# A one-step delay in the attention query stage and interleaved layer norms at the token-tile seams of a linear-attention plus ternary-FFN layer

**Profiler page.** One profiled execution on the slowest core, in us unless ns is written; L12 is line 12 of the kernel. 1 busy time (PEld: TensorE's weight loads), 2 busy tenths in 40 slices (PEclk: granted clock), 3 DMA queues, 4 the chain that ended last, 5 costly groups with the idle time before them and its releaser, 6 DMA issues.

```text
span 5076.4 us, 42351 instructions; the slowest of 8 cores (5042.0 to 5076.4 us)
## 1 busy us (share of the span) xinstructions
PE 3062.4 (60%) x11722; PEld 1222.2 (24%) x11722; DVE 1804.4 (36%) x3251; ACT 1001.2 (20%) x1409; POOL 495.9 (10%) x774
## 2 busy tenths in 40 slices
PE   2344444454776665355554333437999489949996
PEld 0111111111222222022221111112444134413442
DVE  0122222222333333588786666662012400250023
ACT  1566664443221001000000000001100111001100
POOL 1000000000000111033332222220000000000000
PEclk9677776676787888588887666768999799969998
DMA  9545554322011334266664444443443334434443
GB/s 169 155 152 152 151 157 107 84 75 67 13 23 34 100 101 120 58 190 190 190 192 134 149 136 134 134 131 124 140 163 125 129 134 156 154 108 137 154 150 108
DMA packets 215230, 644.61 MB, mean 127 GB/s; under 512 B 30674, under 2 KB 34770, under 8 KB 202708
## 3 DMA queue, kind: packets, MB, share of 16 engines
q1 hardware_dynamic: 161716, 486.66, 31.5%
q0 software_dynamic: 53280, 155.24, 11.0%
HBM read 578.87 MB, written 100.66 MB: 134 GB/s over the span
## 4 chain that ended last, share of the span: by engine, by line
PE 35%; DVE 25%; DMA 21%; ACT 10%; issue 7%; DVEq 1%; POOL 1%; ACTq 0%; SPq 0%; POOLq 0%
PE PB L784 16%; PE PB L736 10%; DMA arnE<-w 7%; DVE arnC L675 6%; PE PB L432 6%; DMA arnE<-xt 5%; DVE arnE L667 5%; DVE arnE L672 4%; DMA arnC<-w1q 4%; ACT arnE L263 3%; ACT arnE L268 3%; DMA w1q<-arnC 2%; PE PB L407 2%; DVEq L99 1%; DVE arnE L439 1%
## 5 line engine op out<-in xcount | busy, mean ns | idle before, releaser
L736 PE MATMUL PB<-arnB,arnC 128*128 128x512 bf16 x4096 | 1000.8, 403 | 493.1 <-DVE arnC L675 270.4
L784 PE MATMUL PB<-arnA,arnC 128*128 128x512 bf16 x4096 | 957.5, 399 | 430.7 <-DVE arnC L675 430.7
L736 PEld LDWEIGHTS PB<-arnB,arnC 128*128 128x128 bf16 x4096 | 406.5, 102 | 1091.8 <-issue 701.7
L784 PEld LDWEIGHTS PB<-arnA,arnC 128*128 128x128 bf16 x4096 | 414.7, 102 | 973.0 <-issue 536.8
L793 DVE TENSOR_SCALAR arnE<-PB,b_sb 128x512 f32<-128x512 f32 x64 | 48.0, 751 | 1408.7 <-PE PB L784 1408.7
L744 ACT ACTIVATE arnA<-PB,b_sb 128x512 bf16<-128x512 f32 x256 | 176.5, 689 | 1082.5 <-PE PB L736 1082.5
L675 DVE SCALAR_TENSOR_TENSOR arnC<-arnE 128x512 bf16<-128x512 f32 x512 | 354.5, 692 | 94.0 <-DMA w1q<-arnC 27.5
L545 PE MATMUL PB<-arnB,arnC 128*128 128x512 bf16 x1024 | 274.8, 432 | 134.1 <-DVE arnE L560 133.9
L432 PE MATMUL PB<-arnA,arnC 128*128 128x512 bf16 x1024 | 338.8, 505 | 17.4 <-DVE arnE L442 9.2
L263 ACT ACTIVATE arnE<-arnE 128x1024 f32<-128x1024 f32 x256 | 270.7, 1057 | 235.7 <-DMA arnE<-w 178.6
L806 ACT ACTIVATE arnE<-arnB 128x512 f32<-128x512 f32 x64 | 40.4, 632 | 1353.9 <-DVE arnB L797 1353.9
(11 more groups left out here) (144 smaller groups left out, 1819.9 us busy)
## 6 DMA issues: line engine op xcount, KB each, us to landing
arnE<-w SPq DMA_DIRECT2D x256, 512.0 KB, 3.6
arnE<-w SPq DMA_DIRECT2D x512, 256.0 KB, 3.5
arnC<-w1q SPq DMA_DIRECT2D x192, 512.0 KB, 3.4
arnC<-w2q SPq DMA_DIRECT2D x96, 1024.0 KB, 5.0
w1q<-arnC POOLq DMA_DIRECT2D x256, 128.0 KB, 3.7
w2q<-arnC POOLq DMA_DIRECT2D x256, 128.0 KB, 2.6
arnE<-xt POOLq DMA_DIRECT2D x64, 256.0 KB, 3.7
y1s<-arnE POOLq DMA_DIRECT2D x64, 256.0 KB, 2.4
```

The lines of the kernel that those rows point to most:

```text
L736: e.matmul(o, l, r, start=s, stop=z),
L784: e.matmul(o, l, r, start=s, stop=z),
```

**Old kernel.**

| | us |
|---|---|
| device time, median of 3 (5071.91 to 5079.17) | 5073.29 |
| the profiled execution: its own time / span of its slowest core | 5077.98 / 5076.4 |
| TensorE matmul busy (60% of the span) | 3062.4 |
| VectorE busy (36%) | 1804.4 |
| ScalarE busy (20%) | 1001.2 |
| query projection matmuls (L432), first to last start | 778.6 to 1567.7 |
| 32 matmuls 128x512 bf16 in a dense stretch of L736 (at 4016.79) | 7.07 |
| median from issue to landing, 256 KB load `arnE<-w` | 3.5 |
| median from issue to landing, 256 KB store `y1s<-arnE` | 2.4 |

**Computes.**

```python
# attention (16 query heads, 4 key/value heads, head size 128)
q, k, v = x @ Wq.T + bq, x @ Wk.T + bk, x @ Wv.T + bv
sq, sk  = elu(q) + 1, elu(k) + 1
kv      = einsum('bhsd,bhse->bhde', sk, v)          # sums over all 4096 tokens
qkv     = einsum('bhsd,bhde->bhse', sq, kv)
norm    = einsum('bhsd,bhd->bhs', sq, sk.sum(axis=2))
attn    = (qkv / (norm + 1e-6)) @ Wo.T
x = layernorm(x + attn)
# FFN; w1, w2 quantised to -1, 0, 1 by a threshold of 0.7 * mean|w|
h = gelu(x @ w1_q.T + b1)
x = layernorm(x + h @ w2_q.T + b2)                  # 2048 -> 8192 -> 2048
```

**Change tried.** Three parts. In the query stage `emit_qkv` is split: the matmuls with `kv` and the norm row and ScalarE's two operations stay, while the broadcast matmul and VectorE's copy and product go to `emit_qkv_B`, which is emitted one step later, behind the next 16 projection matmuls; the two PSUM tiles involved are doubled. In the FFN the addition of the bias `b2` goes from VectorE to ScalarE. LN1 of chunk `dc` of the next token tile is emitted directly behind LN2 of chunk `dc` of this tile, where before it followed behind all 16 chunks of LN2; it uses another scratch slice. The other edits are tokens of the quantisation that are passed in another form.

```diff
--- before.py
+++ after.py
@@ -370,7 +370,9 @@
         return Gap[:, (ic % 2) * 2048 + t * 512: (ic % 2) * 2048 + (t + 1) * 512]
 
     q_free = [None, None]
-    qkv_free = nrm_free = rbc_free = None
+    qkv_free = [None, None]
+    nrm_free = [None, None]
+    rbc_free = None
     attnT_tok = [None] * 16
     qkv_last_mm = [None] * 16
     sq_toks = [[None] * NT for _ in range(16)]
@@ -378,32 +380,15 @@
     last_q_mm = [None] * 16
     thr_done = None
 
-    def emit_qkv(ic, t):
-        nonlocal qkv_free, nrm_free, rbc_free
-        kvh = ic // 4
-        kv_l = kvsb.ap()[:, kvh * 129: kvh * 129 + 128]
-        ks_l = kvsb.ap()[:, kvh * 129 + 128: kvh * 129 + 129]
-        sq_t = sq_tile(ic, t)
-        tqkv = p.op("tensor", lambda e, o=PB[2].ap(), l=kv_l, r=sq_t:
-                    e.matmul(o, l, r, start=True, stop=True),
-                    waits=[sq_toks[ic][t], t_kv_ev, qkv_free], inc=sT)
-        tnrm = p.op("tensor", lambda e, o=PB[3].ap()[0:1, :], l=ks_l, r=sq_t:
-                    e.matmul(o, l, r, start=True, stop=True),
-                    waits=[nrm_free], inc=sT)
-        qkv_last_mm[ic] = tnrm
-        j = (ic * NT + t) % 2
-        u_r, r_r = row(0 + j), row(2 + j)
-        tu = p.op("scalar", lambda e, o=u_r, a=PB[3].ap()[0:1, :],
-                  b=c_eps_at.ap():
-                  e.activation(o, a, AF.Ln, bias=b),
-                  waits=[tnrm, uro[j], st_["c_eps_at"],
-                         t_bkr if ic == 0 else None,
-                         t_bvr if ic == 0 else None], inc=sC)
-        nrm_free = tu
-        tr = p.op("scalar", lambda e, o=r_r, a=u_r, s2=c_none.ap():
-                  e.activation(o, a, AF.Exp, scale=s2),
-                  waits=[st_["c_none"]], inc=sC)
-        tbc = p.op("tensor", lambda e, o=PB[4].ap(), l=ones_k1.ap(), r=r_r:
+    qkv_pend = []
+
+    def emit_qkv_B():
+        nonlocal rbc_free
+        if not qkv_pend:
+            return
+        ic, t, qp, j, tqkv, tr = qkv_pend.pop(0)
+        tbc = p.op("tensor", lambda e, o=PB[4].ap(), l=ones_k1.ap(),
+                   r=row(2 + j):
                    e.matmul(o, l, r, start=True, stop=True),
                    waits=[tr, rbc_free], inc=sT)
         uro[j] = tbc
@@ -413,11 +398,42 @@
         tdv = p.op("vector",
                    lambda e,
                    o=Bbf[:, ic * 2048 + t * 512: ic * 2048 + (t + 1) * 512],
-                   a=PB[2].ap(), b=Esl(0):
+                   a=PB[2 if qp == 0 else 5].ap(), b=Esl(0):
                    e.tensor_mul(o, a, b), waits=[tqkv], inc=sV)
-        qkv_free = tdv
+        qkv_free[qp] = tdv
         if t == NT - 1:
             attnT_tok[ic] = tdv
+
+    def emit_qkv(ic, t):
+        kvh = ic // 4
+        kv_l = kvsb.ap()[:, kvh * 129: kvh * 129 + 128]
+        ks_l = kvsb.ap()[:, kvh * 129 + 128: kvh * 129 + 129]
+        sq_t = sq_tile(ic, t)
+        qp = (ic * NT + t) % 2
+        tqkv = p.op("tensor", lambda e, o=PB[2 if qp == 0 else 5].ap(),
+                    l=kv_l, r=sq_t:
+                    e.matmul(o, l, r, start=True, stop=True),
+                    waits=[sq_toks[ic][t], t_kv_ev, qkv_free[qp]], inc=sT)
+        tnrm = p.op("tensor",
+                    lambda e, o=PB[3 if qp == 0 else 6].ap()[0:1, :],
+                    l=ks_l, r=sq_t:
+                    e.matmul(o, l, r, start=True, stop=True),
+                    waits=[nrm_free[qp]], inc=sT)
+        qkv_last_mm[ic] = tnrm
+        j = (ic * NT + t) % 2
+        u_r, r_r = row(0 + j), row(2 + j)
+        tu = p.op("scalar", lambda e, o=u_r,
+                  a=PB[3 if qp == 0 else 6].ap()[0:1, :],
+                  b=c_eps_at.ap():
+                  e.activation(o, a, AF.Ln, bias=b),
+                  waits=[tnrm, uro[j], st_["c_eps_at"],
+                         t_bkr if ic == 0 else None,
+                         t_bvr if ic == 0 else None], inc=sC)
+        nrm_free[qp] = tu
+        tr = p.op("scalar", lambda e, o=r_r, a=u_r, s2=c_none.ap():
+                  e.activation(o, a, AF.Exp, scale=s2),
+                  waits=[st_["c_none"]], inc=sC)
+        qkv_pend.append((ic, t, qp, j, tqkv, tr))
 
     for ic in range(16):
         for t in range(NT):
@@ -447,6 +463,7 @@
             m4_ = p.op("vector", lambda e, o=sq_tile(ic, t), a=Esl(1), b=Esl(2):
                        e.tensor_add(o, a, b), waits=[m3_], inc=sV)
             sq_toks[ic][t] = m4_
+            emit_qkv_B()
             if ic >= 1:
                 emit_qkv(ic - 1, t)
         last_q_mm[ic] = tq
@@ -544,7 +563,9 @@
                            s=(icc == 0), z=(icc == 15):
                            e.matmul(o, l, r, start=s, stop=z),
                            waits=[wo_tok[dc], attnT_tok[icc], wo_free[par],
-                                  thr_done if (dc == 0 and t == 0) else None],
+                                  thr_done if (dc == 0 and t == 0) else None,
+                                  attnT_tok[15] if (dc == 0 and t < 2)
+                                  else None],
                            inc=sT if icc == 15 else None)
             wo_mm_done = two
             xs = (dc * NT + t) % 2
...
+    def emit_ln1_dc(t, dc):
+        x1d = Bfap[:, dc * 512:(dc + 1) * 512]
+        x1b = Bbf[:, 16384 + dc * 512: 16384 + (dc + 1) * 512]
+        tld = dma("sync", x1d, y1s[t, dc],
+                  waits=[y1_wr[t][dc], x1_free[dc],
+                         wo_mm_done if t == 0 else None])
+        ta1 = p.op("vector", lambda e, o=Esl(1), a=x1d, b=Abc1(t):
+                   e.tensor_mul(o, a, b),
+                   waits=[tld, ab_done[t],
+                          y_free[0] if (t == 0 and dc == 0) else None,
+                          y_free[1] if (t == 0 and dc == 0) else None,
+                          ln1tmp_free[0] if (t > 0 and dc == 0) else None],
+                   inc=sV)
+        ta2 = p.op("vector", lambda e, o=x1d, a=Esl(1), b=Bbc1(t):
+                   e.tensor_add(o, a, b), inc=sV)
+        x1_ready[dc] = ta2
+        x1bf_ready[dc] = p.op("vector", lambda e, o=x1b, a=x1d:
+                              e.tensor_copy(o, a), inc=sV)
+
+    ln1tmp_free = [None]
+    ytmp_free = None
     for t in range(NT):
-        for dc in range(DC):
-            x1d = Bfap[:, dc * 512:(dc + 1) * 512]
-            x1b = Bbf[:, 16384 + dc * 512: 16384 + (dc + 1) * 512]
-            tld = dma("sync", x1d, y1s[t, dc],
-                      waits=[y1_wr[t][dc], x1_free[dc],
-                             wo_mm_done if t == 0 else None])
-            ta1 = p.op("vector", lambda e, o=Esl(0), a=x1d, b=Abc1(t):
-                       e.tensor_mul(o, a, b),
-                       waits=[tld, ab_done[t],
-                              y_free[0] if (t == 0 and dc == 0) else None,
-                              y_free[1] if (t == 0 and dc == 0) else None],
-                       inc=sV)
-            ta2 = p.op("vector", lambda e, o=x1d, a=Esl(0), b=Bbc1(t):
-                       e.tensor_add(o, a, b), inc=sV)
-            x1_ready[dc] = ta2
-            x1bf_ready[dc] = p.op("vector", lambda e, o=x1b, a=x1d:
-                                  e.tensor_copy(o, a), inc=sV)
+        for dc in (range(DC) if t == 0 else []):
+            emit_ln1_dc(t, dc)
...
             x1d = Bfap[:, dc * 512:(dc + 1) * 512]
-            tv1 = p.op("vector", lambda e, o=Esl(0), a=PB[2 + par].ap(),
+            tv1 = p.op("scalar", lambda e, o=Esl(0), a=PB[2 + par].ap(),
                        b=b2_sb.ap()[:, dc:dc + 1]:
-                       e.tensor_scalar(o, a, b, None, ALU.add),
-                       waits=[tmm, t_b2], inc=sV)
+                       e.activation(o, a, AF.Identity, bias=b),
+                       waits=[tmm, t_b2, ytmp_free], inc=sC)
             out_free[par] = tv1
             tv2 = p.op("vector", lambda e, o=x1d, a=Esl(0), b=x1d:
-                       e.tensor_add(o, a, b), waits=[x1_ready[dc]], inc=sV)
+                       e.tensor_add(o, a, b), waits=[x1_ready[dc], tv1],
+                       inc=sV)
+            ytmp_free = tv2
             if dc == 0:
                 p.op("vector", lambda e, o=S2N: e.memset(o, 0.0),
                      waits=[xres_tok[0] if t == 0 else None], inc=sV)
@@ -863,6 +907,8 @@
             x1_free[dc] = wr
             out_last = wr
             x1_ready[dc] = None
+            if t + 1 < NT:
+                emit_ln1_dc(t + 1, dc)
 
     p.op("sync", None, waits=[tok for tok in _q["gpsimd"]["last"]
                               if tok is not None])
```

More of the change, by code:

```diff
@@ L643, in build_nc @@
     out_last = None
-    qres = {"rr": 0, "stage_free": [None] * 4, "b_free": [None, None],
+    qres = {"rr": 0, "stage_free": [None] * 4, "b_free": None,
             "wr_w1": [[None] * 4 for _ in range(64)],
-            "wr_w2": [[None] * 16 for _ in range(16)], "lastB": None}
+            "wr_w2": [[None] * 16 for _ in range(16)], "lastB": None,
+            "lastV": None, "usedC": False, "usedV": False}
     gwr_w1 = [[], []]
@@ L667, in quant_piece @@
```

(45 more changed lines are left out.)

**After the run.** Run time went up by 1.1%.

The change made the kernel about 1% slower: 5136.84 us against 5083.31 us, medians of 10 executions each; the ratio is 1.0106, 95% interval 1.0071 to 1.0141, some 54 us. In some executions of every kernel (three of each ten here, and all five of the kernel with the interleaving alone) the cores of one die or of both ran at a lower granted clock and took some per cent longer; every ratio leaves these out. The profiled execution took 5135.38 us, its slowest core (core 1) 5133.8 us.

A forecast was written before the change was run, and what follows sets the result against it. The prediction took TensorE's in-order queue to bound the query stage and VectorE's the three seams between token tiles. From 5073 us, +333 for the seams and -235 for the query stage gave about 5170 us, range 5080 to 5240.

The forecast's parts named there:

- The query stage: Query stage: the broadcast one step later ends TensorE's wait for ScalarE; steps of 5 to 6 us, about -235 us in sum.
- a burst of reduction jobs: Query stage, ScalarE's eight bursts: TensorE runs one more group ahead; four steps take 45 us instead of 58.6, some 105 us saved.
- the rest of the stage: Query stage, the 31 steps without reduction jobs: 9.8 us falls to 5 to 6 a step, saving about 130 us.
- The seams: Three seams between token tiles: VectorE pays each chunk's round trip serially; 105 plus some 6 us each, together 333 us more.
- The serial chain of norm, store, load and norm: Each seam chunk: 1.6 us norm, 3.56 to load issue, 2.5 to 3.5 load, 2.1 first norm; about 10.3, 165 for 16.
- the first 16 matmuls, bunched behind the last chunk: End of each seam: the first 16 matmuls bunch behind the last chunk, some 6 us more a seam.
- The bias addition on ScalarE: FFN: moving the bias add to ScalarE is nearly neutral, since VectorE still waits for it.
- The net: Whole kernel: 5073 + 333 - 235, about 5170 us; faster 0.11, same 0.02, slower 0.87.
- the right sign: Whole kernel: the change makes it slower, chance 0.87.
- The strongest other way: Query stage dense at full clock saves 300 us, seams add 200: about 4975 us; faster was given 0.11.

**Why the prediction was right on the sign and high on the size.**

The main cause of the 1% loss is the order in VectorE's queue at the three seams between token tiles. With the first layer norm (LN1) of a chunk placed directly behind the second (LN2) of the same chunk, VectorE waits some 6 us per chunk (5.88 in the row of one chunk, 6.3 in the mean) for a store to land and a load to follow it into the same buffer; a chunk costs 9.7 to 10.2 us instead of 3.7, a seam about 100 us more, and the three some 300 us. That outweighs the 252 us that the query stage gained. The interleaving alone, put into the kernel before, cost some 303 us; the query part alone gained about 260.

- **The query stage, forecast at -235 us, gave -252.** The mechanism was the one forecast: the matmul that spreads the norm's inverse (the broadcast) no longer waits 2.9 us for ScalarE, a step went from 9.8 to 5.24 us (forecast: 5 to 6), and four steps with a burst of reduction jobs from 58.6 to 44.3 us (forecast: 45). On core 3 the first nine `ic`, where the bursts fall, gave 125 us, forecast at 105, and the rest of the stage 132, forecast at 130; so the term that was too small is that of the bursts. With the query part alone the kernel ran at 0.948 (0.943 to 0.954) of the time of before. Both halves of the edit are needed (tried with LN1 back behind all of LN2 and the bias addition on ScalarE): with the delay but one PSUM tile each the ratio was 1.006 (1.002 to 1.010), with two tiles but no delay 1.002 (0.998 to 1.005). The forecast did not name the second tile as a condition; without it TensorE's next product waits 3.27 us for VectorE to read the last one.
- **Of the 4.5 us saved in a step 2.9 are the wait, and most of the rest is the clock.** The 16 matmuls fell from 5.31 to 3.6 us as the granted clock rose from 0.80 to 1.00 in this stretch. That it hangs on the gap was tried: that wait of 3.27 us, at another place in the step, brought them back to 5.04 us. The Trainium skill, page "TensorE: Matmul & The Clock Gate", section "What's actually happening", says that the array runs at 1.2 or 2.4 GHz according to how busy TensorE has been; by that rule, the two traces agree (0.80 with the gap, 1.00 without).
- **The seams, forecast at 111 us each and 333 in all, cost 306, about 102 each.** The serial chain of norm, store, load and norm was the forecast mechanism, and the lag shows it to be the cause: with LN1 no, one or three chunks behind LN2, a chunk costs 9.7 to 10.2, 4.8 to 5.3 and 3.7 us. The mis-sized terms were small: from LN2's end to the load's issue 3.4 us in the mean, where 3.56 had been taken, and 2.8 us from there to LN1's start, where 2.5 to 3.5 was allowed. One chunk's wait was thus 6.3 us and not 6.6, which is some 7 us less a seam (98 more than before, not 105); and the first 16 matmuls, bunched behind the last chunk, cost some 4 us a seam and not 6. A rival explanation, that interleaving costs by itself whatever the distance, fell: three chunks behind, with the query part in, the kernel ran at 0.955 (0.951 to 0.958) of before. But it gains nothing either: with no interleaving at all it was 0.948.
- **What a transfer of 256 KB takes.** In the seam both the store and the load took 2.6 us from issue to landing (median); in the seam before, where those of several chunks were under way at once, either took about 5 us. The Trainium skill, page "DMA: Bandwidth & Descriptors", section "Anatomy of one DMA — SWDGE (gpsimd) path", gives for a transfer issued from GpSimd, as the store is, about 2.0 us fixed, most of it the receipt of the write, plus the bytes over 436 GB/s; that makes 2.6 us as an estimate from the page, and the changed kernel's trace agrees for the store. The load is issued from SyncE, of which that section does not speak.
- **Smaller stages.** The output projection took 3 us less and the FFN of tile 0, where VectorE quantises the weights, 5 us more (medians of the cores), neither forecast. On cores 0 and 1 that tile grew by 25 and 31 us; there VectorE waited 31 and 35 us for the load of weights, against 0 to 3 on the others. It is neither the interleaving nor those two cores as such: in the kernel with the delay, one PSUM tile each and no interleaving it was cores 4 and 5 (waits of 35 and 39 us). What picks the cores, no run here settles.
- **The net.** Forecast +97 us (5170 against 5073), measured +54: the seams were forecast 27 us too high and the gain of the query stage 17 us too low. Both errors point the same way, so the right sign is not owed to two that cancel. The strongest other way that had been named, a query stage that saves 300 us beside seams that cost 200, did not come.

The bias addition on ScalarE was called nearly neutral, and nothing speaks against it: a kernel with that move and the doubled tiles, but without the delay and the interleaving, measured 1.002 (0.998 to 1.005) of before.

**What to carry to other kernels.**

Where a loop has a store of a buffer, a load into it and a consumer of the load, do not emit the consumer next to the producer in an in-order queue: put at least the round trip's worth of that engine's other work between them, here some 6 us against 3.7 us a chunk, so two chunks or more by that sum (one and three were tried, two were not). Or leave the consumers behind the whole loop: here that was the fastest of all. The same delay is a gain when the engine that waits has independent work to run ahead, but here only because the buffers were doubled along with it; the delay without the second tile only moved the wait. And count what a gap of 3 us does to TensorE's clock: here it made the matmuls around it 1.4 to 1.7 us longer per 16.

**What was not expected of the hardware.**

The lag of one chunk did not even out: since VectorE's queue holds LN1 of one chunk, LN2 of the next but one and so on in a fixed order, waits of 0.5 and 2 us alternate, and the cost per chunk is half of round trip plus work: (5.9 + 3.7) / 2 = 4.8 us, or 5.0 with the mean round trip of 6.3; measured were 4.8 to 5.3. In the seam of the changed kernel TensorE's row names the load of `w1q` as what ended its gap of 155.58 us; that load stands behind the last load of x1 in the same queue, so the releaser that a row names was here only the last link of a chain that VectorE and the two transfers set.
